# Attention values on four 32-column tiles, divided with tokens on the partitions, and modulation sums spread over other engines and times

**Profiler page.** The page is one execution under the profiler, slowest core; times in us unless marked ns, Lnnn a source line. Parts: engine busy times, 40 slices in busy tenths (PEclk is TensorE's granted clock), DMA queues, the critical chain, the costliest instruction groups (busy, mean ns, idle before and its releaser), DMA issues. The chain is left out here.

```text
span 257.8 us, 3161 instructions; the slowest of 8 cores (248.8 to 257.8 us)
## 1 busy us (share of the span) xinstructions
PE 229.4 (89%) x1092; PEld 167.8 (65%) x1092; DVE 171.4 (66%) x375; ACT 94.9 (37%) x166; POOL 109.7 (43%) x125
## 2 busy tenths in 40 slices
PE   0769988999989599988979849999989999999995
PEld 0756756878878349856648737576656565548782
DVE  5972578999694983597732786679675940495442
ACT  7322572544446023300334412556435466202010
POOL 8520000099999333591599999000820000002800
PEclk9985999999999965999999967999999999999999
DMA  5989300467619970002930000600000000000002
GB/s 112 285 201 322 146 0 1 150 199 252 204 23 298 281 294 2 0 4 45 369 74 0 3 0 0 203 4 0 0 0 3 0 1 0 3 0 0 4 0 81
DMA packets 15214, 22.97 MB, mean 89 GB/s; under 512 B 1949, under 2 KB 5021, under 8 KB 15198
## 3 DMA queue, kind: packets, MB, share of 16 engines
q1 hardware_dynamic: 15198, 22.77, 28.5%
HBM read 21.72 MB, written 0.52 MB: 86 GB/s over the span
## 5 line engine op out<-in xcount | busy, mean ns | idle before, releaser
L668 ACT ACTIVATE PR<-K 128x512 f32<-128x512 f32 (+2 forms) x48 | 24.8, 524 | 22.5 <-PE K L1311 22.2
L1329 PE MATMUL X<-PR,vals 128*128 128x512 f32 (+3 forms) x96 | 32.5, 442 | 0.1
L767 DVE SCALAR_TENSOR_TENSOR wsum<-wmod,silu,wsum 128x512 f32<-128x512 f32 x36 | 31.7, 881 | 1.0
L409 POOL TENSOR_TENSOR vareps<-mv,epscol 128x1 f32<-128x1 f32 x14 | 2.8, 202 | 65.3 <-DVE mv L708 65.3
L1309 PE MATMUL K<-QS,KS 128*128 128x512 f32 (+2 forms) x48 | 25.8, 545 | 0.0
L605 ACT ACTIVATE PR<-K 128x512 f32<-128x512 f32 x32 | 19.1, 597 | 13.9 <-PE K L1089 13.3
L423 POOL TENSOR_SCALAR gsign<-gate 128x512 bf16<-128x512 f32 x4 | 8.5, 2117 | 36.0 <-ACT gate L538 36.0
L809 DVE TENSOR_REDUCE mcol<-X 128x1 f32<-128x512 f32 x32 | 21.5, 684 | 2.0 <-PE X L1071 1.9
L1288 PE MATMUL X<-KS,QS 96*128 96x512 f32 (+1 forms) x64 | 20.6, 392 | 1.4 <-DVE mcol L930 0.8
L930 DVE CUSTOM_DVE_ANT_0 war<-X,maskq 128x384 f32<-128x384 f32 (+3 forms) x32 | 15.0, 488 | 7.9 <-PE X L1288 7.8
L912 DVE RECIPROCAL sums<-X 64x256 f32<-64x256 f32 x6 | 10.6, 1760 | 13.3 <-PE X L1329 13.0
(11 more groups left out here) (261 smaller groups left out, 538.4 us busy)
## 6 DMA issues: line engine op xcount, KB each, us to landing
wmod<-in_wmod SPq DMA_DIRECT2D x10, 1024.0 KB, 7.7
wmod<-in_wmod SPq DMA_DIRECT2D x8, 256.0 KB, 7.8
x<-in_x SPq DMA_DIRECT2D x4, 256.0 KB, 5.2
wbase<-in_wbase SPq DMA_DIRECT2D x1, 1024.0 KB, 12.8
wq<-in_wq SPq DMA_DIRECT2D x1, 1024.0 KB, 10.9
wo<-in_wo SPq DMA_DIRECT2D x1, 1024.0 KB, 14.9
wbase<-in_wW SPq DMA_DIRECT2D x1, 1024.0 KB, 7.7
wq<-in_wQK SPq DMA_DIRECT2D x1, 1024.0 KB, 5.5
```

Of the source, the lines that this page charges most:

```text
L668: act.activation(PR[:, kh % 2, o:o + w], bank(f"e1.{u}")[:, 0:w], ACT.Exp, scale=HD1 ** -0.5)\
L767: dve.scalar_tensor_tensor(out=wsum[:, n % 2, :], in0=w, scalar=f, in1=wsum[:, n % 2, :], op0=ALU.mult, op1=ALU.add).then_inc(s_mstep if c ...
L1329: mm = pe.matmul(bank(job)[:, kt * P:N], vals[:, at:at + P], PR[:, kh % 2, o:o + 2 * KW[kt]], start=(j == 0 and kt == 0), stop=(j == HEADS ...
```

**Starting point.**

| | us |
|---|---|
| time, median of 3 | 259.67 |
| span of the profiled execution, slowest core | 257.8 |
| PE busy | 229.4 (89%) |
| DVE busy | 171.4 (66%) |
| POOL busy | 109.7 (43%) |
| ACT busy | 94.9 (37%) |
| layer 0 value products (L1103) | 39 to 86 in the span |
| layer 1 value products (L1329) | 161 to 226 in the span |

**Computes.**

```python
mod = (silu(c) @ wmod).reshape(4, 6, 1, 512)              # per layer: 512 x 3072 weights, one row c per sequence
sa, ca, ga, sb, cb, gb = mod[:, 0], ..., mod[:, 5]
ga = (2 * (ga >= 0) - 1) * maximum(abs(ga), 0.25)         # gb likewise
h = layernorm(x) * (1 + ca) + sa
x = x + ga * attention(h)                                 # layer 0: 8 heads of 8, keys 512, softmax / 8
h = layernorm(x) * (1 + cb) + sb                          # layer 1: 32 query heads, 8 key heads of 16, causal
x = x + gb * ffn(h)                                       # mixture of low-rank experts on a dense product
```

**Patch.** Value products: weights of 32 columns, and four products (two heads by two halves of the tokens in layer 0, four query heads in layer 1) go to the four 32-partition strips of one bank. ScalarE copies the bank to `raw`, a product with columns of the identity turns it so that tokens are on the partitions with each head's sum beside its values, VectorE inverts and multiplies there, and a transposition brings the result back for the output product. Layer 1 does this for each key head within the loop. The first two modulation rows are summed on TensorE from the loaded weights; gates are bounded as 128 x 4 columns and then spread to rows by a product; the other modulations stand in other places. Maxima are split by reductions.

```diff
-RING = 2
+RING = 3
+BETWEEN0 = [(3, "mx", 1), (5, "gate", 0, 0), (6, "mx", 2), (8, "mc", 0, 5), (12, "gate", 0, 1), (14, "mx", 3),
+            (19, "mc", 0, 3), (22, "mx", 4), (23, "pk", 0), (27, "mc", 0, 4)]
...
-    return min(STEPS * len(QM1), 10 + 4 * (unit + 1), 12 + unit + unit // 2)
+    return min(STEPS * len(QM1), 10 + 4 * (unit + 1), 12 + unit + unit // 3)
...
+            def first_sums(c):
+                pe.wait_ge(ld_first[c], 16)
+                for j in range(4):
+                    mm = pe.matmul(bank("g0")[j * STRIP:(j + 1) * STRIP, 0:HALF], silu[:, c:c + 1].to_broadcast([P, STRIP]),
+                                   wfirst[:, c, j * HALF:(j + 1) * HALF], start=(c == 0), stop=(c == CH - 1))
...
-            def values0(h, kt, halves):
...
-                at = PAD + (kt * H0 + h) * P - h * HD0
-                for j in halves:
-                    mm = pe.matmul(bank(job)[:, 0:N // 2], vals[:, at:at + P], PR[:, h % 2, o:o + N // 2],
...
+            def values0(s, kt):
...
+                for odd in range(2):
+                    h = 2 * s + odd
+                    at = PAD + (kt * H0 + h) * STRIP - s % 2 * PAD
+                    for i in range(2):
+                        j = 2 * odd + i
+                        mm = pe.matmul(bank("pv0.0")[j * STRIP:(j + 1) * STRIP, group * HALF:(group + 1) * HALF], vals[:, at:at + STRIP],
+                                       pr_slots[:, (h * TT + kt) % PR_SLOTS, i * HALF:(i + 1) * HALF],
+                                       start=(s % 2 == 0 and kt == 0), stop=last)
...
+            def values1(kh, kts):
...
+                for kt in kts:
+                    at = PAD + (kt * KV + kh) * STRIP
+                    for r in range(REP):
+                        own = PR[:, kh % 2, o:o + 2 * KW[kt]].rearrange("p (t a n) -> p t a n", a=2, n=OWN)[:, :, r % 2, :]
+                        dst = bank(job)[r * STRIP:(r + 1) * STRIP, kt * OWN:NQ].rearrange("p (t n) -> p t n", n=OWN)
+                        mm = pe.matmul(dst, vals[:, at:at + STRIP], own, start=(kt == 0), stop=(kt == TT - 1))
...
+            def picked1(kh):
+                job, w = f"pk1.{kh}", REP * SLOT1
+                for u in range(UT):
+                    mm = pe.matmul(bank(job)[:, NQ + u * w:NQ + (u + 1) * w].rearrange("p (r z) -> p r z", r=REP),
+                                   raw[:, kh % 2, u * P:(u + 1) * P],
+                                   ident[:, :].rearrange("p (r z) -> p r z", r=REP)[:, :, 0:SLOT1], start=True, stop=True)
...
+            def divided(job, src, slots, dst, rec):
+                d = src.shape[-1] - 1
+                filled(dve, job)
+                dve.reciprocal(rec, src[:, :, :, d]).then_inc(drain(job), 1)
+                drained(dve, job, 1)
+                dve.tensor_tensor(dst, src[:, :, :, 0:d], rec[:, :, :, None].to_broadcast([P, rec.shape[1], slots, d]), ALU.mult)\
...
-            for half in range(2):
-                for pr in range(2):
-                    sums_divided(half, pr)
...
+            for kh in range(len(DIVIDED1), KV):
+                divided1(kh)
...
-            modulation(1, 4)
-            keep_clock("ar1", 2)
-            modulation(1, 3)
```

More of the change, by code:

```diff
@@ L254, in build @@
         ld_mod = [sem(f"ld_mod{n}") for n in range(RING)]
-        ld_first = [[sem(f"ld_first{n}_{c}") for c in range(CH)] for n in range(RING)]
+        ld_first = [sem(f"ld_first{c}") for c in range(CH)]
         s_mstep, s_msum = sem("mod_step"), sem("mod_summed")
@@ L321, in row_to_all, with load_mod @@
                 sp.dma_start(dst, v.rearrange("(a n) -> a n", a=1).to_broadcast([P, v.shape[0]])).then_inc(s, 16)
[L323 to L333, removed]
+            def load_mod(n):
+                layer, kind = MODS[n]
+                slot = (n + 2) % RING
+                if n >= RING:
+                    sp.wait_ge(s_msum, n - RING + 1)
+                elif n:
+                    filled(sp, "g0")
+                sp.dma_start(wmod[:, slot, :, :], chunks(t[f"wmod{layer}"])[:, :, kind * D:(kind + 1) * D])\
+                    .then_inc(ld_mod[slot], 16)
             sp.dma_start(c_in[:, :], t["c"]).then_inc(ld["c"], 16)
@@ L357, in _ @@
             sp.dma_start(maskk_f[:, :], t["maskk"]).then_inc(ld["consts"], 16)
-            for i in range(3):
-                load_mod(1, i)
+            load_mod(4)
+            load_mod(5)
             sp.dma_start(wk1[:, :, :], chunks(t["wk1"])).then_inc(ld["kvq1"], 16)
@@ L417, in bounded_gate @@
             def bounded_gate(layer, which):
-                job, n = f"gate{layer}.{which}", 2 * layer + which
-                g = gate[:, which, :]
-                drained(gp, job)
+                kind, n = GATES[which], BOUNDED.index((layer, which))
+                g = modc[:, layer, kind, :]
+                drained(gp, f"mc{layer}.{kind}")
                 gp.tensor_scalar(gsign[:, :], g, 0.0, 0.5, ALU.is_ge, ALU.subtract).then_inc(s_gstep, 1)
@@ L451, in _ @@
             gp.wait_ge(ld["wo0"], 16)
+            drained(gp, "gate0.0")
             gated(wo0[:, :], 0, s_wog)
@@ L455, in _ @@
             gp.wait_ge(ld["ffn0"], 16 * 5)
+            drained(gp, "gate0.1")
             for c in range(CH):
@@ L479, in _ @@
                 deviation(2, q)
-            bounded_gate(1, 0)
             bounded_gate(1, 1)
-            gp.wait_ge(ld["wo1"], 16)
-            for c in range(CH):
-                gated(wo1[:, c, :], 0, s_wog)
             gp.wait_ge(ld["w1"], 16)
+            drained(gp, "gate1.1")
             for c in range(CH):
@@ L495, in _ @@
             gated_bias()
+            bounded_gate(1, 0)
+            gp.wait_ge(ld["wo1"], 16 * REP)
+            drained(gp, "gate1.0")
+            for c in range(CH):
+                gated(wo1[:, c, :], 0, s_wog)
             gp.wait_ge(ld["wqk1"], 16)
@@ L519, in scale_made, with column, first_columns, gate_rows @@
         def scale_made(eng, p):
+            if p == 0:
+                drained(eng, "m0")
+                return
             for kind in (3 * (p % 2), 3 * (p % 2) + 1):
-                drained(eng, f"mod{p // 2}.{kind}")
+                drained(eng, f"mc{p // 2}.{kind}")
         @block.scalar
         def _(act):
-            def modulation(layer, kind):
-                job = f"mod{layer}.{kind}"
+            def column(layer, kind):
+                job = f"mc{layer}.{kind}"
                 filled(act, job)
-                act.activation(modc[:, layer, kind, :], bank(job)[:, 0:CH], ACT.Identity, bias=ones[:, 0:1] if kind % 3 else 0.0)\
+                act.activation(modc[:, layer, kind, :], bank(job)[:, 0:CH], ACT.Identity, bias=ones[:, 0:1] if kind in (1, 4) else 0.0)\
                     .then_inc(drain(job), 1)
-            def gate_sum(layer, which):
+            def first_columns():
+                filled(act, "m0")
+                made = bank("m0")[:, 0:2 * CH].rearrange("p (m k h) -> p m k h", k=2, h=2)
+                for kind in range(2):
+                    act.activation(modc[:, 0, kind, :].rearrange("p (h m) -> p m h", h=2), made[:, :, kind, :], ACT.Identity,
+                                   bias=ones[:, 0:1] if kind else 0.0).then_inc(drain("m0"), 1)
+            def gate_rows(layer, which):
                 job = f"gate{layer}.{which}"
@@ L592, in _ @@
                 copy(QS0[0:STACK, s, :], "sq0.1", bank("sq0.1")[0:STACK, :])
+            column(0, 2)
             def maxima0(i):
@@ L618, in _ @@
                 modulated(2, c)
-            gate_sum(1, 1)
+            column(1, 5)
             filled(act, "k1")
@@ L659, in _ @@
                 if u % len(KM1) == 0 and kh >= 2:
[L660 to L665, removed]
+                    filled(act, f"pv1.{kh - 2}")
                 filled(act, f"e1.{u}")
@@ L669, in _ @@
                     .then_inc(drain(f"e1.{u}"), 1)
-                between(BETWEEN1, u, modulation, gate_sum, maxima1, queries, key_stack1, query_stack1)
+                between(BETWEEN1, u, {"mc": column, "gate": gate_rows, "mx": maxima1, "q": queries, "sk": key_stack1,
+                                      "sq": query_stack1})
+                if u >= 8 and u % len(KM1) == 2:
+                    raw_values1((u - 8) // len(KM1))
+                if u >= 19 and (u - 19) % (2 * len(KM1)) == 0:
+                    turned_values1((u - 19) // (2 * len(KM1)))
+            raw_values1(KV - 1)
+            turned_values1(STEPS - 1)
             def modulated3(c):
@@ L801, in _ @@
             query_rows0(1)
-            parts = [(layer, GATES[kind] if what == "gate" else kind, c)
-                     for _, what, layer, kind in [job for job in BETWEEN0 if job[1] != "mx"] for c in range(CH)]
-            parts += [(1, kind, c) for kind in (1, 2) for c in range(CH)]
+            parts = [(0, kind, c) for kind in (5, 3) for c in range(CH)]
             for n in range(UNITS0):
@@ L837, in _ @@
             step(ins)
-            for j in range(2):
```

(104 more changed lines are left out.)

361 lines of the change are left out of this document (188 added, 173 removed).

**Predicted.** TensorE was taken to bound both attention loops, with VectorE limiting layer 1's after the change. Savings of 11 + 11 + 5 + 2 + 3 = 32 us lead from 259.7 to about 228 us, range 215 to 243.

**Outcome.** New time over old: 0.9638, so faster.

| | before | after |
|---|---|---|
| time, median, us | 259.67 as told above; 265.44 over the 4 runs of the comparison | 250.36 over 4 runs; 250.04 over the comparable three |
| ratio to before, comparable runs | 1 | 0.9638, 95% interval 0.9543 to 0.9733 |
| profiled span, slowest core, us | 257.8 | 248.3 |
| granted clock, median of each die | 0.968, 0.965 | 0.928, 0.934 |

In some runs of either kernel the cores of one die (0 to 3, or 4 to 7) run at a lower clock and the time is longer; such runs are left out of the ratios, and of the experiment on quarter maxima only cores 4 to 7 of the profiled run are used.

A forecast was written before the change was run, and what follows sets the result against it.

The forecast's parts named there:

- That the value products get shorter: Both attention loops: four 32-column tiles halve the value products, about 14 us (layer 0) and 17 us (layer 1) off TensorE.
- That freed TensorE time would mostly reach the end: Both attention loops: of the TensorE time saved, 11 us in each layer comes off the kernel's time.
- That VectorE alone would set layer 1's loop: Layer 1's attention loop: VectorE's maxima, modulation parts, divisions and splits limit it, at 52 to 55 us instead of 65.
- Its step of 11 us off: Layer 0's attention: shorter value products on TensorE, of about 14 us saved there, take 11 us off the time.
- The division at the end: End of layer 1's attention: small division, pick, transposition and copy, about 4 us, replace 9.1 us of reciprocals and products: minus 5.
- The two modulations behind it: Behind the division ending layer 1's attention: two modulations leave the path, minus 2 us.
- The start: Ahead of the first scaled tile: the first modulation rows, 6 us, leave VectorE; weights must still land: minus 3 us.
- The rival that would have made it slower: Value products: tiles do not overlap, shape changes drain TensorE, about 266 us; chance of slower by over 2%: 0.03.

**Why the prediction missed by 22 us.**

The time went from 259.7 to 250.4 us, ratio 0.964, where 228 us had been forecast. The direction was right and the size was not. The forecast, and what the medians over the eight cores of each profiled run show (they add up to 9.7 us):

| | forecast, us off | measured, us off |
|---|---|---|
| start, up to layer 0's first query-major score | 3 | 0.6 longer |
| layer 0's attention, with what follows up to layer 1's first score | 11 | 8.3 |
| layer 1's attention | 11 | 1.3 |
| from its last exponential to the end | 5 + 2 | 0.7 |

**That the value products get shorter was right, and undersized.** The forecast took two passes of a product to stand one behind the other on a tile and counted on a factor of two, 31 us off TensorE. The trace has 62.1 us before and 20.0 us after (16 groups of 0.57 us in layer 0, 8 times 0.79 + 0.57 us in layer 1), 42 us less. With most of the products on one tile, the kernel took 280.05 us, 29.7 us more, and a group took 1.84 us instead of 0.57. That is 3.2 times for four tiles. The Trainium skill, page "TensorE: Matmul & The Clock Gate", section "Part 3: Packing small matmuls — row/col tiling", says that products on different column tiles run at the same time, and measured 2.38 times for three tiles of 512 columns; this case's trace agrees, with 3.2 for four.

**That freed TensorE time would mostly reach the end was the step that failed, in layer 1 above all.** The forecast turned 31 us of TensorE into 22 us of loop time, 11 in each layer, and for layer 1 it set one bound only, VectorE's own sum of work. Layer 1's attention, from the first query-major score to the last exponential, took 79.3 us before and 78.0 us after, although its value products had shrunk from 34.6 to 10.9 us. This is the main cause of the small gain: the freed time was filled again. Three things did it; the forecast put the first two at nothing and priced the third by itself.

- More work of its own on TensorE. With the picks and the transpositions for the division by tokens made twice, the kernel took 259.2 us, 8.8 us more; the forecast priced one pick and one transposition at the end and none in the loops. Their first copy, by that measure, costs about as much, which was not run. The change also put the products of modulations into layer 1's loop, 5.8 us of busy time on TensorE on the slowest core, where the kernel before had none; no run takes these out. That added TensorE time is on the path is shown by the value products made twice: 269.0 us, 18.6 us more.
- Time at half clock. TensorE pauses 1.7 us ahead of layer 0's first scores, where VectorE is at the first gate's sums, and 1.6 us for VectorE's maxima at 184 us, and behind each the granted clock falls to 0.50 (1.2 GHz), for 24 and 14 us on the slowest core. Every core has 7 to 24 us of half clock in layer 0's loop and 10 to 14 us where layer 1's query-major scores end, and none had them before; in all a core was at half clock for 17 us before and 36 us after. With filling products at such places the clock rose from 0.93 to 0.98 and the time fell to 245.15 us, by 5.2 us, with more work on TensorE. That it is the shorter products that let the clock fall is not settled. For it speaks that with most of them on one tile, and so long again, seven of eight cores had a clock of 1.00 in all of layer 1's attention; against it, that with every value product made twice it was 0.88 to 0.96 up to the last query-major score. The first pause comes of where the gate's sums stand; with these back in the loop the clock fell all the same, at 36 to 46 us. The second stretch was mostly gone (3.4 us or none) when layer 1's query-major scores ran ahead as fast as in the kernel before, and layer 1's attention then took 74.1 us on the median core.
- Waits for VectorE. With layer 1's maxima taken over a quarter of the columns, and TensorE's work the same, layer 1's attention took 68.3 us at a clock of 1.00. With whole maxima and the clock also at 1.00 (two cores of the kernel with filling products) it took 73.3 us, and 78.0 us on the median core of the kernel after. So 5 us are VectorE's, and about 5 us go with the clock. With the 12 modulation parts in this loop cut to 8 columns, some 6 us less of VectorE, the time fell by 2.9 us, to 247.43.

These costs are not additive, and how much of the 42 us each took is shown for none exactly. That the maxima held up the kernel before as much was not run.

**That VectorE alone would set layer 1's loop, at 52 to 55 us instead of 65, misread the loop.** On the slowest cores the phase with query-major scores lasts 56.6 us before and 57.7 us after, and VectorE is busy for 42.5 and 42.4 us of it, so it was not full. Behind it stand 23 of the 48 key-major units before and 20 after, for which VectorE has little to do (3.5 us after), and these took another 23.4 and 21.9 us. A sum of VectorE's work bounds the first phase only. The second was TensorE's, and it ran at a clock of 0.80 (0.80 to 0.89 over the cores) where it had been 1.00; with the clock at 1.00 it took 18.1 us.

**Layer 0 came nearest.** Its step of 11 us off is 8.3 us, if the stretch up to layer 1's first score is taken in, where the last value products and two reciprocals of 1.76 us had stood before. On the two slowest cores 7.3 us of the gain lie between the attentions (59.5 to 52.2 us), but there the kernel before had 10 us of half clock, from 93 to 103 us; on three other cores such a stretch lay inside layer 0's attention. Over all cores the part between took 53.8 us before (51.0 to 59.5) and 52.2 us after. Which part of the change gave how much was not run.

**The division at the end (forecast 5 us) was sized too high.** The four reciprocals and products, 9.1 us, did go. But in the kernel before twelve of the sixteen passes of output products ran beside them:

```profile
225.95 5.34 PE L1373 MATMUL K<-wo,oT 128*128 128x512 f32 x12
```

In the kernel after the same twelve stand on the chain, behind the loop, and the last division behind them. It reads (start, us, what):

```profile
213.43 5.35 PE K L1481 x12
218.78 0.41 PE X L1461 x4
...
219.21 0.22 DVE srec L892
...
219.45 0.30 DVE otok L894
...
219.80 0.45 PE X L1472 x2
...
220.28 0.39 ACT oT L595
...
220.72 1.14 PE K L1481 x2
...
221.95 0.70 DVE xq L774
```

From the last exponential to the end of the last output product it was 11.5 us (222.0 to 233.5) and is 9.8 us (212.7 to 222.5): 1.7 us.

**The two modulations behind it (forecast 2 us) gave nothing.** They had stood in the pause of the last norm: from the last output product to the first activation of the last stage it was 4.6 us with them (233.5 to 238.1) and is 5.9 us without (222.5 to 228.4), with the clock at 0.50 from 227 to 230 us on this core.

**The start (forecast 3 us) came and went.** The first scaled tile starts at 17.8 us and not at 20.3, but the first gate's sums now stand between it and the low parts, and the first exponential starts at 38.2 us on the median core, where it was 35.1. With these sums back in the loop it started at 35.4 us on a core where it had been 39.2, and the kernel took 249.3 us, not clearly less than 250.4.

**The rival that would have made it slower, tiles that do not overlap and drain, was refuted.** Value products on one tile cost 29.7 us more than on four. The Trainium skill, page "TensorEngine Tiling (Array Packing)", section "Key Properties", says that a change of the tiling mode drains TensorE. In the traces eight passes take 0.57 us on the four tiles and sixteen take 1.00 us, so eight more cost 0.43 us, and 0.14 us a group is a fixed cost. On one tile eight passes take 1.84 us, 0.12 us above the 1.72 us that such products took before (4 x 0.43). Such a drain may be in it, but no run here takes it apart; at 32 groups it is some 4 us in all.

**What to carry to other kernels.**

Time freed on the engine that looks like the limit is worth only what is left once three things are priced: the small products that the new layout adds, whom the engine waits for in each phase of the loop once it is faster, and whether new pauses bring the clock down. Here the value products gave back 42 us, a second copy of the new picks and transpositions cost 8.8 us, layer 1's maxima held up their loop by 5 us at full clock, and time at half clock doubled, from 17 to 36 us a core. Where an engine has new pauses, filling products are a cheap trial: more work made this kernel 5.2 us faster. And compare all cores of a profile: the two slowest ones put 7.3 us of the gain between the attentions, where the median core had 1.6.

**What the runs showed of the hardware.**

- Two passes of one product, recorded one behind the other on the same 32-column tile, do not spoil the overlap with the other tiles: eight passes of 256 columns took 0.57 us on four tiles and 1.84 us on one. Sixteen passes on four tiles took 1.00 us. So eight more passes cost 0.43 us on four tiles, where such products took 4 x 0.43 = 1.72 us in the kernel before, a factor of four, and 0.12 to 0.14 us a group comes on top in either form.
- The granted clock was 0.50 from 29 to 53 us, on core 6, behind a pause of 1.7 us and smaller gaps; TensorE was recorded busy for 1.3 to 2 of every 2 us in that time. A product of 512 columns was recorded with 0.63 us there and 0.40 us at full clock. Cores of one run differ in this: core 7 of the kernel after had a mean clock of 0.957 and a span of 238.2 us, core 6 0.902 and 248.3 us.
- VectorE's masked maximum over every fourth of 512 columns took 0.39 us, over all 512 of them 0.69 us, and over 128 columns side by side 0.29 us.
